# Moving loads, keys and values in the first stage of a gated cross-attention and expert block

## The chip, the cores and the metric

The kernel runs on the 8 cores of one Trainium2 chip. Each core computes 4 of the 32 batches and exchanges nothing with the others; the time of a run is that of its slowest core, in device microseconds. Three runs of the kernel before gave 64.26, 64.77 and 65.01 us.

## The reference, cut to what matters

```python
x = x + tanh(g_xattn[0]) * xattn(layernorm(x), ctx_1024)   # 32 x 100 x 128, causal, so 100 context rows count
x = x + tanh(g_ffn[0]) * ffn(layernorm(x))

# xattn: 16 heads of 8
q, k, v = x @ Wq.T, ctx @ Wk.T, ctx @ Wv.T
scores = where(causal, (q . k) * 8 ** -0.5, -inf)
y = softmax(scores) @ v;  return y @ Wo.T + bo

# ffn: 8 experts, 2 chosen per token
logits = tokens @ router_w.T;  top 2, softmax over the two
h = gelu(tokens @ w1[e]);  out = sum of weight[e] * (h @ w2[e])
```

## The kernel before, in words

The names: PE is TensorE, ACT ScalarE, DVE VectorE, POOL GpSimd; SP only issues transfers. A core has T = 400 tokens, 4 batches of TQ = 100, in two halves of TH = 200 (batches 0, 1 and batches 2, 3). The order of every engine's work is written out by hand, each engine runs its list in order, and semaphores join them.

**Loads.** SP's queue takes x of the first half (`xin`), x of the second half, the context of the second half (`cT`), `small` (the weights of values, output and router, the bias and the gates), and then the experts' weights `wraw` in four transfers. ACT's queue takes the keys' weights, the context of the first half, and the queries' weights (`wkq_in[:, 1]`), in this order.

**Keys and queries.** Each key and query is held as a rounded part (fp32r) and a rest, in four copies (TERMS = 4) on 32 rows for each head of 8, and one product over the 32 rows sums the cross terms. ACT widens the weights fourfold (`expand_kq`, line 653), PE projects with the widened weights (`project_kq`, line 341) in eight steps of the table `KQ`: (which, half, pair) with which = 0 for keys and 1 for queries. ACT rounds each result (`round_kq`, line 659) and DVE adds the rest where a row wants it (`rest_kq`, line 820) into `k_rows` and `q_rows`. The first four steps are the keys and the queries of batches 0 and 1, steps 4 and 5 the keys of batches 2 and 3, steps 6 and 7 their queries. x is normalised before that: statistics and application on DVE (lines 801 to 811), the reciprocal root on POOL (line 259), the turning on PE (`turn_x`, line 351).

**Attention.** It runs in 8 units of 8 heads (two to a batch). For unit u PE writes the causal mask (line 375) and the scores (line 380), DVE takes each row's maximum (line 851), PE turns the maxima (`turn_max`, line 415), ACT copies them (`copy_max`, line 683), PE adds them through `pick` (`add_offsets`, line 425) to the turned scores (line 385), ACT exponentiates (line 694), and PE multiplies by the values (`times_v`, lines 446 and 450). The values themselves are projected on PE (line 517) after the scores of unit 2. In the same units ACT rounds the experts' weights (`round_weights`, line 668) and POOL makes their rests (line 310), all eight before the normalisations of the second stage (lines 259 and 319), of which `turn_x1` (line 468) wants the first two.

**Experts.** Router, hidden layers, GELU, second layers and gating follow; PE is nearly always busy in them and the change does not touch them.

The lists of the engines around the change stand in the functions below.

Of the kernel before, what the change touches and what calls it, by code (L numbers as in the profile page):

```python
# [22 lines left out]
HEADS, HD = 16, 8  # L23
# [32 lines left out]
def build(nc, x_tok, ctx_t, w_kq, w_small, w_exp, y_out):  # L56
    with ExitStack() as stack:
# [45 lines left out]
        kq_round = sb("kq_round", [128, 8, 2 * TH], F32R)  # L103
        k_rows = sb("k_rows", [128, NB, QUADS, TQ], F32R)
        q_rows = sb("q_rows", [128, NB, QUADS, TQ], F32R)
# [52 lines left out]
        KQB, XTB, VB = (0, 1, 2, 3, 4, 5, 6, 7), 6, 7  # L158
# [28 lines left out]
        v_ps, v_done = sem("v_ps"), sem("v_done")  # L187
        s_scores, s_max, s_turned = sem("s_scores"), sem("s_max"), sem("s_turned")
# [18 lines left out]
        KQ = ((0, 0, 0), (0, 0, 1), (1, 0, 0), (1, 0, 1), (0, 1, 0), (0, 1, 1), (1, 1, 0), (1, 1, 1))  # L207
# [16 lines left out]
        def head_rows(rows, n, b, a):  # L224
            return rows[32 * n:32 * n + 32, b, a, :]

        @block.sync
        def _(sp):
            sp.dma_start(xin[:, 0:HB2, :], x_tok[:, 0:HB2, :]).then_inc(ld_x[0], 16)
            sp.dma_start(xin[:, HB2:NB, :], x_tok[:, HB2:NB, :]).then_inc(ld_x[1], 16)  # L230
            sp.dma_start(cT[:, TH:T], ctx_t[:, TH:T]).then_inc(ld_c[1], 16)
            sp.dma_start(small[:, :], w_small[:, :]).then_inc(ld_small, 16)
            for i in range(LOADS):
# [15 lines left out]
        def _(pool):  # L249
# [26 lines left out]
            pool.wait_ge(ln_xn, NB)  # L276
# [57 lines left out]
        def _(pe):  # L334
            def project_kq(s):

                which, half, pair = KQ[s]
                src = (cT, xT)[which]
                for i in range(2):
                    out = ps[:, KQB[s], 0:2 * TH].rearrange("p (b a t) -> p a b t", a=2, b=HB2)[:, i]  # L340
                    mm = pe.matmul(out, wkq[:, which, 2 * pair + i, :],  # L341
                                   src[:, half * TH:(half + 1) * TH].rearrange("c (b t) -> c b t", b=HB2),
                                   start=True, stop=True)
                mm.then_inc(kq_ps, 1)

# [8 lines left out]
            def wait_scores(u):  # L354
                if u == 0:
                    pe.wait_ge(kq_done, 4)
                if u == UNITS // 2:
                    pe.wait_ge(kq_done, 8)

            def wait_turned(u):  # L360
                if u < 2:
                    pe.wait_ge(kq_done, (4, 6)[u])
                if u == UNITS // 2:
                    pe.wait_ge(kq_done, 8)
# [3 lines left out]
            def mask_scores(u):  # L368
                if u == 0:
                    pe.wait_ge(c_causal, 2)  # L370
                    pe.wait_ge(kq_done, 2)
# [58 lines left out]
            def times_v(u):  # L430
# [3 lines left out]
                if u == 0:  # L434
                    pe.wait_ge(kq_done, 7)
                    pe.wait_ge(v_done, 1)
                    pe.wait_ge(c_ones, 2)
                if u == 2:
                    pe.wait_ge(kq_done, 8)
# [48 lines left out]
            keep_warm(WARM, VB)  # L488
            pe.wait_ge(ld_c[0], 16)
            pe.wait_ge(c_kq, 1)  # L490
            project_kq(0)
            turn_x(0)
            project_kq(1)
# [4 lines left out]
            pe.wait_ge(ld_c[1], 16)  # L498
            project_kq(4)
            turn_x(1)  # L500
# [3 lines left out]
            project_kq(5)  # L504
# [6 lines left out]
            project_kq(6)  # L511
            mask_scores(2)
            scores(2)
            turn_max(1)
            pe.wait_ge(ld_small, 16)
            for b in range(NB):
                mm = pe.matmul(ps[0:TQ, VB, b * D:(b + 1) * D], cT[:, tokens(b)], wv, start=True, stop=True)  # L517
            mm.then_inc(v_ps, 1)
            for u in range(1, UNITS):
                add_offsets(u)  # L520
                if u + 2 < UNITS:
# [6 lines left out]
                if u == 1:  # L528
                    pe.wait_ge(v_done, 2)
                    project_kq(7)  # L530
# [114 lines left out]
        def _(act):  # L645
            act.dma_start(wkq_in[:, 0, :], w_kq[:, 0, :]).then_inc(ld_kq[0], 16)
            act.dma_start(cT[:, 0:TH], ctx_t[:, 0:TH]).then_inc(ld_c[0], 16)
            act.dma_start(wkq_in[:, 1, :], w_kq[:, 1, :]).then_inc(ld_kq[1], 16)
# [432 lines left out]
```

## Time and profile before

| | us |
|---|---|
| Runs | 64.26, 64.77, 65.01 (median 64.77) |
| The profiled execution's own time | 65.15 |
| Its span on the slowest core (core 3) | 63.4 |
| Spans of the eight cores | 61.3 to 63.4 |
| PE busy | 55.4 (87%) |
| DVE, ACT, POOL busy | 45.2, 34.9, 29.7 |

The span goes from the first to the last instruction of a core; the time of the execution has 1.75 us more around it. A chain of waits is read from the last instruction back to what released each step. A matmul's end in the profile is modelled, and neighbouring matmuls overlap in it.

### The profile page before, as it was taken

How to read it: one execution, taken by the hardware profiler on the slowest of the kernel's cores; microseconds unless marked ns; L12 is line 12 of the kernel's file. 1: busy time of each engine (PE TensorE's matmuls, PEld its weight loads, DVE VectorE, ACT ScalarE, POOL GpSimd, SP SyncE). 2: the span in 40 equal slices, each digit the busy share in tenths (PEclk: the TensorE clock that was granted, in tenths of full speed). 3: DMA queues.
4: the chain of work that ended last, by engine and by line, in shares of the span. 5: the costliest groups of instructions: out<-in, count | busy, mean ns of one | idle time of the engine just before them, and what ended most of it. 6: DMA issues, size and time to landing. Idle time of an engine off the chain costs nothing.

```text
span 63.4 us, 1705 instructions; the slowest of 8 cores (61.3 to 63.4 us)
## 1 busy us (share of the span) xinstructions
PE 55.4 (87%) x673; PEld 44.6 (70%) x673; DVE 45.2 (71%) x111; ACT 34.9 (55%) x70; POOL 29.7 (47%) x55
## 2 busy tenths in 40 slices
PE   2999919999999999999999799799999999999300
PEld 0327719667797776777888597699969997999100
DVE  2979326968184648888856975599889677999960
ACT  0650094615959489886259548289796768500000
POOL 5908589606996808799462533042005563200000
PEclk9999999999999999999999999999999999999995
DMA  0779979950000000000000000000001756000011
GB/s 0 178 113 199 156 211 310 388 220 18 10 5 0 0 0 10 0 0 10 5 0 16 0 0 0 0 0 0 0 7 16 105 178 229 0 0 0 0 64 66
DMA packets 2404, 3.98 MB, mean 63 GB/s; under 512 B 268, under 2 KB 1884, under 8 KB 2396
## 3 DMA queue, kind: packets, MB, share of 16 engines
q1 hardware_dynamic: 1964, 3.64, 21.4%
q10 hardware_dynamic: 432, 0.23, 1.7%
q8 instruction: 5, 0.08, 0.5%
q14 instruction: 3, 0.02, 0.1%
HBM read 3.66 MB, written 0.22 MB: 61 GB/s over the span
## 4 chain that ended last, share of the span: by engine, by line
PE 64%; DMA 10%; DVE 9%; ACT 6%; issue 5%; ACTq 1%; DVEq 0%
PE ps L545 14%; DMA wkq_in<-w_kq 10%; PE ps L341 7%; PE ps L380 6%; PE ps L573 5%; PE ps L425 5%; PE ps L446 5%; DVE gated L1006 5%; PE ps L450 4%; PE ps L375 4%; PE ps L385 2%; PE ps L457 2%; DVE late L1017 2%; PE ps L415 2%; PE ps L517 2%
## 5 line engine op out<-in xcount | busy, mean ns | idle before, releaser
L851 DVE TENSOR_REDUCE row_max<-ps 100x8 bf16<-100x800 f32 x8 | 7.9, 991 | 3.8 <-PE ps L380 3.4
L310 POOL TENSOR_TENSOR w_lo<-wraw,w_hi 128x512 fp32r<-128x512 f32 (+1 forms) x8 | 9.0, 1141 | 3.0 <-ACT w_hi L668 3.0
L892 DVE TENSOR_TENSOR h_lo<-hidden,h_hi 128x400 fp32r<-128x400 f32 (+1 forms) x8 | 7.4, 919 | 0.8 <-ACT hidden L778 0.8
L694 ACT ACTIVATE probs<-ps 100x800 f32<-100x800 f32 x7 | 5.9, 838 | 3.4 <-PE ps L425 3.3
L331 POOL TENSOR_TENSOR acc<-acc,gated 128x400 f32<-128x400 f32 x3 | 3.8, 1273 | 7.4 <-DVE gated L1006 7.4
L259 POOL TENSOR_TENSOR rstd<-var_eps,minus_half 100x1 f32<-100x1 f32 (+1 forms) x6 | 3.7, 611 | 6.1 <-DVE var_eps L808 6.0
L545 PE MATMUL ps<-x1T_hi,w_hi 128*128 128x200 f32 (+1 forms) x22 | 5.6, 335 | 0.9 <-ACT x1T_hi L719 0.9
L771 ACT ACTIVATE h_hi<-ps 128x800 fp32r<-128x800 f32 (+1 forms) x6 | 4.4, 738 | 2.6 <-PE ps L545 2.5
L446 PE MATMUL ps<-probs,vals 128*32 128x100 f32 x128 | 5.7, 254 | 0.0
L485 PE MATMUL ps<-zeros 128*128 128x512 bf16 x11 | 4.6, 586 | 1.2 <-DVE zeros L826 1.2
L659 ACT ACTIVATE kq_round<-ps 128x400 fp32r<-128x400 f32 x8 | 4.0, 502 | 3.0 <-PE ps L341 3.0
L450 PE MATMUL ps<-probs,ones 128*32 128x100 f32 x128 | 5.6, 249 | 0.0
L380 PEld LDWEIGHTS ps<-k_rows,q_rows 32*100 32x100 f32 x64 | 3.4, 161 | 2.8 <-issue 2.0
L778 ACT ACTIVATE hidden<-ps 128x800 f32<-128x800 f32 (+1 forms) x7 | 5.2, 761 | 0.0
L545 PE MATMUL ps<-x1T_hi,w_lo 128*128 128x200 f32 (+1 forms) x22 | 5.0, 307 | 0.0
L545 PE MATMUL ps<-x1T_lo,w_hi 128*128 128x200 f32 (+1 forms) x22 | 4.9, 310 | 0.0
L341 PE MATMUL ps<-xT,wkq 128*128 128x200 f32 x16 | 3.5, 350 | 1.5 <-ACT xT L663 1.5
L1006 DVE TENSOR_TENSOR gated<-ps,gate_all 128x400 f32<-128x400 f32 (+1 forms) x9 | 4.7, 522 | 0.0
L545 PEld LDWEIGHTS ps<-x1T_hi,w_hi 128*128 128x128 f32 x22 | 3.5, 190 | 1.5 <-ACT x1T_hi L719 1.2
L380 PE MATMUL ps<-k_rows,q_rows 32*100 32x100 f32 x64 | 4.4, 257 | 0.1
L341 PE MATMUL ps<-cT,wkq 128*128 128x200 f32 x16 | 4.4, 411 | 0.0
L820 DVE SCALAR_TENSOR_TENSOR k_rows<-kq_round,lo_rows,ps 128x400 fp32r<-128x400 f32 x4 | 2.4, 629 | 2.8 <-ACT kq_round L659 2.7
(123 smaller groups left out, 138.1 us busy)
## 6 DMA issues: line engine op xcount, KB each, us to landing
wraw<-w_exp SPq DMA_DIRECT2D x4, 512.0 KB, 10.3
gate_all<-gate_rows SPq DMA_DIRECT2D x4, 200.0 KB, 4.4
xin<-x_tok SPq DMA_DIRECT2D x2, 100.0 KB
y_out<-y SPq DMA_DIRECT2D x2, 100.0 KB, 1.7
small<-w_small SPq DMA_DIRECT2D x1, 197.0 KB, 6.4
wkq_in<-w_kq ACTq DMA_DIRECT2D x2, 64.0 KB, 4.8
cT<-ctx_t ACTq DMA_DIRECT2D x1, 100.0 KB, 3.6
cT<-ctx_t SPq DMA_DIRECT2D x1, 100.0 KB, 6.1
```

The source lines that it names most:

```text
L310: pool.tensor_tensor(out=w_lo[:, e, 0:to], in0=wraw[:, e, 0:to], in1=w_hi[:, e, 0:to].bitcast(F32), op=ALU.subtract).then_inc(w_l, 1)
L341: mm = pe.matmul(out, wkq[:, which, 2 * pair + i, :], src[:, half * TH:(half + 1) * TH].rearrange("c (b t) -> c b t", b=HB2), start=True, ...
L380: return pe.matmul(ps[0:TQ, SB + j, a * TQ:(a + 1) * TQ], head_rows(q_rows, n, b, a), head_rows(k_rows, n, b, a), start=False, stop=True, ...
L446: pe.matmul(ps[n * QW:(n + 1) * QW, OB[b], 0:TQ], head_values(b, (2 * i + j) * PLACES + n), probs[:, u % 2, j * PLACES + n, :], start=(i = ...
L450: mm = pe.matmul(ps[n * QW:(n + 1) * QW, OB[b], SUMS_AT:SUMS_AT + TQ], head_ones((2 * i + j) * PLACES + n), probs[:, u % 2, j * PLACES + n ...
L485: pe.matmul(ps[:, bank, :], zeros[:, 0:128], zeros[:, :], start=True, stop=True)
L545: mm = pe.matmul(ps[:, HB[e] + f, t0:t1], w[:, e, f * 128:(f + 1) * 128], h[:, t0:t1], start=(i == 0), stop=(i == 2))
L694: act.activation(probs[0:TQ, u % 2, :, :].rearrange("k (j s) q -> k j (s q)", j=2), ps[0:TQ, STB[u % 2]:STB[u % 2] + 2, 0:T], ACT.Exp, sca ...
L778: act.activation(hidden[:, e % HIDS, :, t0:T], src, ACT.Gelu).then_inc(f_gelu, 1)
L851: dve.tensor_reduce(row_max[:, u % 2, :].rearrange("q (j s) -> q j s", j=2), ps[0:TQ, SB:SB + 2, 0:T].rearrange("q j (s k) -> q j s k", k=TQ),
L892: dve.tensor_tensor(out=h_lo[:, e % HALVES, :, t0:t1], in0=hidden[:, e % HIDS, :, t0:t1], in1=h_hi[:, e % HALVES, :, t0:t1].bitcast(F32), ...
L1006: dve.tensor_tensor(out=gated[:, e % GATED, t0:t1], in0=ps[:, bank, t0:t1], in1=gate_all[:, e, t0:t1], op=ALU.mult).then_inc(f_gated, 1)
```

## The change

SP's queue becomes: x of the first half, the queries' weights, the context of the second half, x of the second half, `small`, experts' loads 0 and 1, then a wait for the keys described below, one write to HBM, a wait for it, four reads from HBM, and experts' loads 2 and 3. ACT's queue keeps its first two loads.

The keys of batches 2 and 3 are no longer projected with widened weights. PE projects them once with the plain weights (`project_flat`, one product of 200 columns), ACT rounds them, DVE takes the rest (`k_part`, 128 x 2 x 200), SP writes both to HBM (`k_flat`, 205 KB) and reads them back four times into every fourth row of `k_rows` (102 KB each). To allow it, the four copies of an element now lie next to each other (n d t in place of n t d), and the scores of unit 4 wait for the four reads. `KQ` has six steps; steps 4 and 5 are the queries of batches 2 and 3.

Three of four batches' values are projected ahead of the first mask, the fourth ahead of the turning of the second x. `turn_max(1)` stands ahead of the mask of unit 2. DVE applies the first layer norm before it looks at the second half's x, and the second half's application comes behind the fourth `rest_kq`. POOL no longer waits for `ln_xn` before it makes `pick`. ACT rounds the experts' weights one to two units later.

```diff
-        KQB, XTB, VB = (0, 1, 2, 3, 4, 5, 6, 7), 6, 7
+        KQB, XTB, VB, RAWB = (2, 3, 4, 5, 6, 7), 6, 7, 0
...
-        KQ = ((0, 0, 0), (0, 0, 1), (1, 0, 0), (1, 0, 1), (0, 1, 0), (0, 1, 1), (1, 1, 0), (1, 1, 1))
+        KQ = ((0, 0, 0), (0, 0, 1), (1, 0, 0), (1, 0, 1), (1, 1, 0), (1, 1, 1))
...
             sp.dma_start(xin[:, 0:HB2, :], x_tok[:, 0:HB2, :]).then_inc(ld_x[0], 16)
+            sp.dma_start(wkq_in[:, 1, :], w_kq[:, 1, :]).then_inc(ld_kq[1], 16)
+            sp.dma_start(cT[:, TH:T], ctx_t[:, TH:T]).then_inc(ld_c[1], 16)
             sp.dma_start(xin[:, HB2:NB, :], x_tok[:, HB2:NB, :]).then_inc(ld_x[1], 16)
-            sp.dma_start(cT[:, TH:T], ctx_t[:, TH:T]).then_inc(ld_c[1], 16)
             sp.dma_start(small[:, :], w_small[:, :]).then_inc(ld_small, 16)
...
+            load_experts(0)
+            load_experts(1)
+            sp.wait_ge(raw_lo, 1)
+            sp.dma_start(k_flat.rearrange("a r h t -> (a r) h t"), k_part[:, :, :].bitcast(F32)).then_inc(st_k, 16)
+            sp.wait_ge(st_k, 16)
+            for t in range(TERMS):
+                sp.dma_start(k_rows[t:128:TERMS, 1, :, :, :].rearrange("p a b t -> p a (b t)").bitcast(F32),
+                             k_flat[:, :, t % 2, :].rearrange("a r t -> r a t")).then_inc(ld_krows, 16)
+            load_experts(2)
+            load_experts(3)
...
-            pool.wait_ge(ln_xn, NB)
             pool.memset(pick[:, :, :], 0.0).then_inc(c_pick, 1)
...
+            def project_flat():
+
+                pe.matmul(ps[:, RAWB, 0:TH], wkq_in[:, 0, :], cT[:, TH:T], start=True, stop=True).then_inc(raw_ps, 1)
...
                 if u == UNITS // 2:
-                    pe.wait_ge(kq_done, 8)
+                    pe.wait_ge(ld_krows, TERMS * 16)
+                    pe.wait_ge(kq_done, 6)
...
             project_kq(0)
+            project_kq(1)
             turn_x(0)
-            project_kq(1)
+            pe.wait_ge(ld_c[1], 16)
+            project_flat()
             pe.wait_ge(c_kq, 2)
             pe.wait_ge(xT_done, 1)
             project_kq(2)
             project_kq(3)
-            pe.wait_ge(ld_c[1], 16)
-            project_kq(4)
-            turn_x(1)
+            pe.wait_ge(ld_small, 16)
+            values(0, NB - 1)
+            pe.wait_ge(raw_lo, 1)
             mask_scores(0)
             scores(0)
             turned(0)
-            project_kq(5)
+            values(NB - 1, NB).then_inc(v_ps, 1)
+            turn_x(1)
             turn_max(0)
             mask_scores(1)
             scores(1)
             add_offsets(0)
             turned(1)
             pe.wait_ge(xT_done, 2)
-            project_kq(6)
+            project_kq(4)
+            turn_max(1)
             mask_scores(2)
             scores(2)
-            turn_max(1)
-            pe.wait_ge(ld_small, 16)
-            for b in range(NB):
-                mm = pe.matmul(ps[0:TQ, VB, b * D:(b + 1) * D], cT[:, tokens(b)], wv, start=True, stop=True)
-            mm.then_inc(v_ps, 1)
             for u in range(1, UNITS):
                 add_offsets(u)
+                if u == 1:
+                    pe.wait_ge(v_done, 2)
+                    project_kq(5)
...
             expand_kq(0)
+            round_kq(0)
             expand_kq(1)
-            round_kq(0)
             copy_xT(0)
-            for s in range(1, 5):
-                round_kq(s)
+            round_kq(1)
+            round_flat()
+            round_kq(2)
+            round_kq(3)
+            copy_max(0)
             copy_xT(1)
-            round_kq(5)
-            copy_max(0)
...
                 if u == 0:
+                    round_kq(4)
+                if u == 1:
+                    round_kq(5)
                     round_weights(0)
...
                 copy_max(u + 1)
                 if u == 0:
-                    round_weights(1)
                     copy_v(0)
                     copy_v(1)
-                if u == 2 or u == 3:
-                    round_weights(2 * u - 1)
-                    round_weights(2 * u)
-                if u == 4:
+                if 2 <= u <= 4:
+                    round_weights(2 * u - 3)
+                    round_weights(2 * u - 2)
+                if u == 5:
                     round_weights(E - 1)
...
+                if half == 0:
+                    dve.wait_ge(ln_rstd, 1)
+                    layer_apply(xn, xin, mv, rstd, ln_xn, 0)
+                    layer_apply(xn, xin, mv, rstd, ln_xn, 1)
             dve.wait_ge(c_rows, 2)
-            for s in range(5):
-                rest_kq(s)
+            rest_kq(0)
+            rest_kq(1)
+            dve.wait_ge(raw_hi, 1)
+            dve.tensor_tensor(out=k_part[:, 1, :], in0=ps[:, RAWB, 0:TH], in1=k_part[:, 0, :].bitcast(F32),
+                              op=ALU.subtract).then_inc(raw_lo, 1)
+            rest_kq(2)
+            rest_kq(3)
+            dve.wait_ge(ln_rstd, 2)
+            layer_apply(xn, xin, mv, rstd, ln_xn, 2)
+            layer_apply(xn, xin, mv, rstd, ln_xn, 3)
...
             maximum(0)
-            rest_kq(5)
             maximum(1)
+            rest_kq(4)
```

## Rows read from the trace of the kernel before

**Rows 1.** Spans and granted TensorE clock of three cores:
```profile
core 1: 62.0 us, clock 1.000
...
core 3: 63.4 us, clock 0.988
...
core 6: 61.3 us, clock 1.000
```
**Rows 2.** Chain of waits of core 3, start us, us, what:
```profile
1.64 6.23 DMA wkq_in<-w_kq
...
12.13 0.55 PE ps L380 x8
...
13.92 0.14 PE ps L415
...
17.76 1.05 PE ps L517 x8
...
22.62 0.22 PE ps L380 x2
...
35.15 0.51 PE ps L468 x4
```
**Rows 3.** Chain of waits of core 1, first 13 us:
```profile
1.64 4.96 DMA wkq_in<-w_kq
...
8.02 1.61 PE ps L341 x8
...
10.87 0.56 PE ps L380 x8
```
**Rows 4.** Chain of waits of core 6, first 13 us:
```profile
1.21 3.33 DMA xin<-x_tok
...
10.06 0.56 PE ps L380 x8
```
**Rows 5.** DVE of core 3 in order of time, start us, us, instruction, count:
```profile
4.71 0.48 DVE L801 BATCH_NORM_STATS2 stats<-xin 100x6 f32<-100x128 f32 x2
...
5.64 0.60 DVE L811 TENSOR_SCALAR xn<-xin,mv,rstd 100x128 f32<-100x128 f32 x2
...
9.03 1.17 DVE L820 SCALAR_TENSOR_TENSOR k_rows<-kq_round,lo_rows,ps 128x400 fp32r<-128x400 f32 x2 [1.98 <-ACT kq_round L659]
10.77 1.31 DVE L820 SCALAR_TENSOR_TENSOR q_rows<-kq_round,lo_rows,ps 128x400 fp32r<-128x400 f32 x2 [0.57 <-ACT kq_round L659]
```
**Rows 6.** Transfers of core 3, KB each, median us to landing:
```profile
wraw<-w_exp SPq DMA_DIRECT2D x4, 512.0 KB, 10.3
gate_all<-gate_rows SPq DMA_DIRECT2D x4, 200.0 KB, 4.4
...
small<-w_small SPq DMA_DIRECT2D x1, 197.0 KB, 6.4
...
cT<-ctx_t SPq DMA_DIRECT2D x1, 100.0 KB, 6.1
```
**Rows 7.** The same of core 5:
```profile
cT<-ctx_t SPq DMA_DIRECT2D x1, 100.0 KB, 5.0
```
**Rows 8.** SP's queue of core 3, start us, us of issuing:
```profile
1.63 0.41 SPq L231 DMA_DIRECT2D cT<-ctx_t  x1
...
2.55 3.88 SPq L235 DMA_DIRECT2D wraw<-w_exp  x4
...
48.01 2.27 SPq L241 DMA_DIRECT2D gate_all<-gate_rows  x4
```
**Rows 9.** ACT of core 3 in order of time:
```profile
25.56 1.13 ACT L668 ACTIVATE w_hi<-wraw 128x512 fp32r<-128x512 f32 x2
```
**Rows 10.** POOL of core 3 in order of time, last rests of weights and second normalisation:
```profile
26.25 3.20 POOL L310 TENSOR_TENSOR w_lo<-wraw,w_hi 128x512 fp32r<-128x512 f32 x3 [0.36 <-ACT w_hi L668]
...
32.18 0.57 POOL L259 TENSOR_TENSOR rstd<-var_eps,minus_half 100x1 f32<-100x1 f32 x1 [1.32 <-DVE var_eps L808]
32.86 0.80 POOL L319 TENSOR_SCALAR x1n<-x,mv,rstd 100x128 f32<-100x128 f32 x1
```

More of the change, by code:

```diff
@@ L224, in head_rows @@
         def head_rows(rows, n, b, a):
-            return rows[32 * n:32 * n + 32, b, a, :]
+            return rows[32 * n:32 * n + 32, b // HB2, a, b % HB2, :]
         @block.sync
@@ L339, in project_kq @@
                 for i in range(2):
-                    out = ps[:, KQB[s], 0:2 * TH].rearrange("p (b a t) -> p a b t", a=2, b=HB2)[:, i]
-                    mm = pe.matmul(out, wkq[:, which, 2 * pair + i, :],
-                                   src[:, half * TH:(half + 1) * TH].rearrange("c (b t) -> c b t", b=HB2),
+                    mm = pe.matmul(ps[:, KQB[s], i * TH:(i + 1) * TH], wkq[:, which, 2 * pair + i, :],
+                                   src[:, half * TH:(half + 1) * TH],
                                    start=True, stop=True)
                 mm.then_inc(kq_ps, 1)
+            def project_flat():
+                pe.matmul(ps[:, RAWB, 0:TH], wkq_in[:, 0, :], cT[:, TH:T], start=True, stop=True).then_inc(raw_ps, 1)
             def turn_x(half):
@@ L488, in _, with values @@
             keep_warm(WARM, VB)
+            def values(b0, b1):
+                for b in range(b0, b1):
+                    mm = pe.matmul(ps[0:TQ, VB, b * D:(b + 1) * D], cT[:, tokens(b)], wv, start=True, stop=True)
+                return mm
             pe.wait_ge(ld_c[0], 16)
@@ L659, in round_kq, with round_flat @@
                 act.activation(kq_round[:, s, :], ps[:, KQB[s], 0:2 * TH], ACT.Copy).then_inc(kq_hi, 1)
+            def round_flat():
+                act.wait_ge(raw_ps, 1)
+                act.activation(k_part[:, 0, :], ps[:, RAWB, 0:TH], ACT.Copy).then_inc(raw_hi, 1)
             def copy_xT(half):
@@ L817, in rest_kq @@
                 which, half, pair = KQ[s]
-                dst = (k_rows, q_rows)[which][:, half * HB2:(half + 1) * HB2, 2 * pair:2 * pair + 2, :]
-                by_batch = lambda flat: flat.rearrange("p (b n) -> p b n", b=HB2)
-                dve.scalar_tensor_tensor(out=dst.rearrange("p b a t -> p b (a t)"),
-                                         in0=by_batch(kq_round[:, s, :].bitcast(F32)),
-                                         scalar=lo_rows[:, which:which + 1],
-                                         in1=by_batch(ps[:, KQB[s], 0:2 * TH]),
-                                         op0=ALU.mult, op1=ALU.add).then_inc(kq_done, 1)
+                dst = (k_rows, q_rows)[which][:, half, 2 * pair:2 * pair + 2, :, :]
+                dve.scalar_tensor_tensor(out=dst.rearrange("p a b t -> p (a b t)"),
+                                         in0=kq_round[:, s, :].bitcast(F32), scalar=lo_rows[:, which:which + 1],
+                                         in1=ps[:, KQB[s], 0:2 * TH], op0=ALU.mult, op1=ALU.add).then_inc(kq_done, 1)
             dve.memset(zeros[:, :], 0.0).then_inc(c_zeros, 1)
@@ L906, in _ @@
                     maximum(u + 2)
-                if u < 2:
-                    rest_kq(6 + u)
+                if u == 1:
+                    rest_kq(5)
                 if u % 2 == 0 and u >= 2:
```

47 lines of the change are left out of this document (17 added, 30 removed).

## The prediction

> **What bounds the kernel now.** I read the spans of the cores first. They do not agree: 62.0 us on core 1, 63.4 on core 3, 61.3 on core 6 [rows 1], and the run's time is that of the slowest. The chain of waits of core 3 shows where it lost them. It begins with the load of the queries' weights, which starts at 1.64 and lands 6.23 us later, at 7.87; from there ACT widens them, PE projects the queries, ACT and DVE round them, and the first scores begin at 12.13 [rows 2]. On core 1 the same load took 4.96 us (landed at 6.60) and the scores began at 10.87 [rows 3]. On core 6 the load is not on the chain: the second half's x is (landed at 4.54), and the scores began at 10.06 [rows 4]. So first scores at 10.06, 10.87 and 12.13 stand beside spans of 61.3, 62.0 and 63.4: 2.07 us at the front are 2.1 at the end. This comparison between cores is the best evidence there is: what moves the first scores moves the end one for one.
>
> Behind the first scores the chain stays on PE almost without a gap to `turn_x1` at 35.15 [rows 2] (over a hundred pieces, all of them PE's). There a piece of PE work that goes away shortens the chain by itself, as long as no other engine is late.
>
> **The first scores.** Today they wait for q_rows, and q_rows for the weights. In the new order the queries' weights are the second transfer on SP's queue. The transfer that stood there on core 6 landed at 4.54 [rows 4], so I take about 4.5 for them, and they stop being last. PE and ACT then go by x: the first half is applied on DVE from 5.64 to 6.24, not earlier than before [rows 5]; turning, copying and the flat product I put at 0.7, and two steps of queries take 1.61 [rows 3], so PE is done at about 8.5. What is late next is DVE. It stands behind the wait for the second half's x, now fourth on SP's queue, before it may do any `rest_kq`, and these are queued behind that wait: statistics and variance 0.93 (from 4.71 to the 5.64 of the next row), two `rest_kq` 1.17, the subtraction for the flat keys 0.32 (half the columns of a `rest_kq` of 0.63), two more `rest_kq` 1.26 (two of 0.63; the row of 1.31 holds a short wait), and 0.04 to PE [rows 5]. That is 3.72 us from the landing of x to the first scores.
>
> When does x land? The trace has nothing in fourth place that is followed by `small`. The nearest row is the third transfer, the second half's context: issued at 1.63 and landed 6.1 us later on core 3, at 7.7 [rows 6, 8], 5.0 later on core 5, at 6.6 [rows 7]. The fourth place has 64 KB more before it than the third had, but ACT's queue beside it carries 64 KB less. The low end is any landing before 6.24, when DVE has applied the first half and could begin; the high end is 7.7. The slowest core counts, yet core 3 was out of line with the others, so for the slowest core I take 7.2, between the two rows. First scores: 7.2 + 3.72 = 10.92, against 12.13: **1.21 gained**. Ends: 6.24 + 3.72 = 9.96 gives 2.17, and 7.7 gives 11.42, so 0.71.
>
> The Trainium skill ("DMA: Bandwidth & Descriptors", section "Issuing engines are not separate DMA queues") speaks against this step: transfers of all issuing engines run on the same 16 DMA engines and interleave, so changing the engine that issues one saves issue time only. By that alone this term would be the issue time of about 0.4 us, from the queue's rows; it is the first rival below.
>
> **The values.** Their eight matmuls are a piece of 1.05 us on the chain at 17.76 [rows 2]. Three quarters of them go into the time when PE waits for DVE before the first scores (PE is done about 8.5, the scores start at 10.92). The cover is `small`, which they wait for: it was issued near 2.1 and took 6.4, so 8.5 [rows 6, 8]; with 0.8 us of matmuls behind it this ends at 9.3, and small could be 1.6 us later before it cost. The last quarter (0.26) lies between the first scores and `turn_max(0)`, where PE had 1.79 us (12.13 to 13.92 [rows 2]) to wait for DVE's maximum, and where the projection of step 5 (0.9) no longer stands. So **1.05 gained**. The other projections keep their number on the chain: steps 6 and 7 of before are steps 4 and 5 now. Steps 4 and 5 of before (keys of batches 2, 3) lay under waits of PE and give nothing.
>
> **Edits at nothing.** `turn_max(1)` ahead of the mask: both wait for maxima that are done while step 4 is projected (0.9 us of cover); without it, 0.1 to 0.3. The new layout of the widened weights, of `lo_rows` and of the rows keeps element counts; no row has an innermost repeat, so I bound it by zero and by doubling the 0.63 us widening, which is under the wait for x either way. POOL's `pick` starts after the second root instead of after four applications; DVE's statistics come later, so it is ready half a microsecond later than now, with about that much to spare before `copy_max(0)`. The second half's applications (0.60) run on DVE while PE computes the first scores.
>
> **The round trip of the keys.** The subtraction ends at 7.2 + 0.93 + 1.17 + 0.32 = 9.6. SP then issues the write, waits, issues four reads (2.27 for four in the row [rows 8]), and they land. The rows are wanted by the scores of unit 4, at 22.62 today [rows 2], 20.4 after 2.26 us of gain. The trace has no such write of 205 KB. A 100 KB load of x took 3.33 us and a 200 KB read of `gate_all` 4.4 [rows 4, 6], both among others; with nothing beside it I put a transfer at 2 (an estimate, half of these). Lower end: the write issued at 9.6 and landed 2 later, the last read issued at 14 and landed 2 later, 16. Upper end: the write waits for the second experts' load (issued about 3, landing 10.3 later at 13.3 [rows 6]), takes two more, reads issued to 17.5, landing 4.4 later as those of `gate_all` [rows 6]: 21.9, 1.5 us late. I take 17, since the experts' transfers ahead are half of before's; cost nothing.
>
> **Sum.** 1.21 + 1.05 = 2.26. The profiled execution took 65.15 (span 63.4, 1.75 around it): 62.9. It stands 0.38 above the median 64.77; a part of this is the late landing of core 3 that I have already halved, so I take off only 0.1. **Forecast 62.8.** About 1% is what a measurement of this kernel tells from no change: 64.1 and 65.4 are the borders.
>
> **Rivals.**
>
> *The loads keep their time* (the rule above, as a mechanism here: the packets of both queues share the engines, and the queries' weights or x land about when they land now). For it: weights and context landed within 0.2 us of each other on core 3 (7.87 and 7.7), so bytes and not the queue may decide. Against it: SP's second transfer took 3.33 us on core 6 [rows 4], and the weights, third on ACT's queue, 4.96 and 6.23 on cores 1 and 3 [rows 2, 3]. Then only the values count: 65.15 - 1.05 = 64.1, or 63.7 with the 0.4 of issuing. Chance 0.15.
>
> *Experts' weights late, ACT blocked: slower.* Loads 2 and 3 are now issued behind the keys' round trip. ACT rounds expert 4 in unit 3, behind the half-size expert 3 (0.4) where experts 5 and 6 start at 25.56 now [rows 9], so at 26.0, which is 23.7 after the gain, and the exponential of the next unit is queued behind it, then PE. By the upper end the last read is issued at 17.5, load 2 lands 10.3 later [rows 6], 27.8: 4.1 late, 1.9 more than gained, 66.9. By the row of `gate_all` (4.4) it lands at 19 to 22, in time. It decides from a landing after 23.7, and ends slower than today from 26. For it only that nothing in the trace shows such a load alone; against it that the 10.3 us are for loads issued behind 600 KB and each other. Chance 0.07.
>
> *The keys' rows late.* By the upper end above 1.5 us, 64.3; half of that, 63.6, is likelier. Chance 0.07.
>
> *POOL is late for `turn_x1`.* POOL ended the rests of the weights at 29.45 and idled 1.32 before the second root, whose normalised x was ready at 33.66 for a use at 35.15 [rows 2, 10]. ACT now rounds the last expert one unit (some 2.4 us) later: rests until 31.85, then two roots and two applications (2 x 1.4 with gaps, 34.7). 0.4 to spare; if POOL is 0.8 slower, 0.4 is lost: 63.2. Chance 0.07.
>
> **How the numbers follow.** Forecast 0.62, the four rivals 0.15, 0.07, 0.07, 0.07, the rest of 0.02 anything slower. Faster by over 1%: forecast and POOL 0.69, most of late keys 0.05, and 0.10 of the first rival (its 63.7 side): 0.84. Slower by over 1%: 0.07 and 0.01. Within 1%: 0.08. The range: low, x never late and the slowest core like the rest, 65.15 - 2.17 - 1.05 - 0.38 = 61.55, set at 61.5; high, the first rival's 64.1. Left out are the slower cases and some of the late keys, about 0.15.
>
> **What would show it.** In the chain of the changed kernel: no load of the queries' weights; instead the second half's x, then DVE's statistics and `rest_kq`, with first scores at 10.0 to 11.5. Line 517's matmuls lie before the first scores and behind them, none between unit 2's scores and `add_offsets(1)`. PE has no wait for a DMA at unit 4's scores; if it has, its length is the late keys. ACT's rounding waits for no load in units 3 and 4. The spans of the cores lie closer together than 61.3 to 63.4. I am wrong if the first scores come no earlier than 11.5 on the slowest core, or if the gain at unit 4 is smaller than at the first scores plus one.

## The result: slower, for a cause that the sum did not have

The changed kernel took 68.13 us (median of six runs, 67.48 to 69.93), the kernel before beside it 65.02 (six runs, 64.26 to 66.43). The ratio is 1.044, with a 95% interval of 1.037 to 1.051. The forecast was 62.8, range 61.5 to 64.1: wrong in sign.

On three of the four chips of the experiments, in many executions of the changed kernel and of its variants and seldom of the one before (3 of 32), pairs of cores ran at a granted clock of 0.81 from about 11 us to the end, with spans of 66 to 69 us, and as the medians below hold such executions, behind each stands what the cores at full clock and the undisturbed executions did.

First the spans and granted clocks of the cores, in the profiled execution of the changed kernel (69.93 us):

```profile
core 0: 68.1 us, clock 0.898
core 1: 60.2 us, clock 0.988
core 2: 61.0 us, clock 0.991
core 3: 60.4 us, clock 0.994
core 4: 61.0 us, clock 0.999
core 5: 65.9 us, clock 0.916
core 6: 60.2 us, clock 0.994
core 7: 60.5 us, clock 0.988
```

Six cores end between 60.2 and 61.0, where the kernel before had 61.3, 62.0 and 63.4 [rows 1]. The change works there. Two cores end 5 and 8 us later, and their mean clock is lower. In the six runs 13 of 48 cores had such a mean (0.90 to 0.93) and spans of 65.5 to 68.1; the median of the other 35 is 60.8. That is one core in four; each of the six runs had at least one such core, and the slowest core is the run's time.

Where the clock is lost is in the page's row of slices (a digit is the granted clock in tenths, a slice 1/40 of the span). Core 0, which the page shows, and then core 5:

```profile
PE   2999898189999999999999989979999999999500
PEclk9999999855555556999999999999999999999999
```

```profile
PEclk9999999975555569999999999999999999999997
```

A single stretch at half clock, the lower of the two levels (1.2 GHz instead of 2.4): from 13.3 us for 13.7 us on core 0, from 13.9 us for 10.2 us on core 5. PE is busy in it almost without a gap, with less to show for it. The same 10 us (start to end, length, then busy us and instructions of PE, of its weight loads, DVE, ACT and POOL, granted clock, DMA share, GB/s), on core 5 and on core 2:

```profile
14.00:24.00 10.00, 10.00 (x94) 7.43 (x95) 3.54 (x5) 4.10 (x9) 3.85 (x15) 0.50 0.64 148
```

```profile
14.00:24.00 10.00, 9.96 (x209) 7.30 (x207) 6.67 (x9) 7.67 (x17) 5.55 (x16) 1.00 0.58 148
```

94 matmuls against 209 in equally full stretches. Ten us at half clock lose half of ten: core 5 ends 65.9 - 60.8 = 5.1 us late. The Trainium skill ("TensorE: Matmul & The Clock Gate", section "🔬 Part 1: The HAM clock gate (the "warmup" mystery)") says that the clock is binary and follows how busy PE has lately been. The two levels are in these rows, and the 0.81 named above is a third, so the clock is binary only for this fall; which recent work let it fall is what the experiments are about.

Core 0 shows one way to it: a wait of 1.4 us of PE right before the fall (start, length, the operation, in brackets the idle time before it and who ended it):

```profile
11.66 0.46 PE L506 MATMUL ps<-small,cT 128*100 128x128 f32 x2
13.53 0.60 PE L370 MATMUL ps<-ident,xn 100*128 100x100 f32 x2 [1.40 <-DVE xn L832]
14.42 0.24 PE L430 MATMUL ps<-ident_bf,row_max 100*8 100x100 bf16 x1 [0.29 <-DVE row_max L877]
```

L370 is `turn_x(1)`, waiting for the second half's applications on DVE. These took 2.78 us on core 0, where the kernel before took 0.60 for such a pair [rows 5]; POOL was writing its masks and `probs` beside them:

```profile
10.69 2.78 DVE L832 TENSOR_SCALAR xn<-xin,mv,rstd 100x128 f32<-100x128 f32 x2
```

```profile
10.74 1.09 POOL L298 TENSOR_SCALAR_AFFINE_SELECT pick<-pick 128x1024 bf16<-128x1024 bf16 x1
11.77 1.47 POOL L302 MEMSET probs<- 128x800 f32 x2
```

Core 5 has no such wait. Its longest idle time in front of the fall is 0.27 us. What differs there is which work fills the time. PE's groups by form between 10 and 14 us (line, operation, tile, count, busy us, mean ns, idle before), core 5 of the changed kernel:

```profile
L395 PE MATMUL ps<-k_rows,q_rows 32*100 32x100 f32 x16 | 1.2, 267 | 0.3 <-DVE q_rows L840 0.3
L506 PE MATMUL ps<-small,cT 128*100 128x128 f32 x7 | 1.2, 284 | 0.0
```

and core 3 of the kernel before, between 10.5 and 14 us:

```profile
L341 PE MATMUL ps<-cT,wkq 128*128 128x200 f32 x8 | 1.8, 345 | 0.0
L375 PE MATMUL ps<-causal,ident_bf 128*128 128x400 bf16 x3 | 0.8, 335 | 0.0
```

Before, 1.8 us of projections of keys (128 rows, 200 columns) stood around the first scores, steps 4 and 5. The change took them out. In their place are values' matmuls (128 x 128 by 100, seven in this stretch), and behind the last of them a short hole. Whole windows of 3.5 us, before (core 3) and after (core 5):

```profile
10.50:14.00 3.50, 3.43 (x33) 2.65 (x32) 2.86 (x4) 1.52 (x5) 1.64 (x5) 1.00 0.83 321
```

```profile
10.50:14.00 3.50, 2.99 (x34) 1.83 (x31) 2.47 (x4) 0.65 (x4) 2.94 (x6) 0.99 0.37 145
```

PE's busy time goes from 3.43 to 2.99 us, that of its weight loads from 2.65 to 1.83. On the eight cores of before the two are 3.43 to 3.50 and 2.29 to 2.65. The six cores of the changed kernel that kept their clock lie between, with 3.08 to 3.33 and 2.23 to 2.49.

### The profile page after: what moved, and what is told of

Its sections match the earlier page's. It is cut to its first block, busy times and chain, and to the rows that moved or that the text cites. A ratio compares the mean times of both kernels' runs of the same rounds, so it can differ in the third digit from the quotient of the medians.

```text
span 68.1 us, 1695 instructions; the slowest of 8 cores (60.2 to 68.1 us)
## 1 busy us (share of the span) xinstructions
PE 59.6 (87%) x667; PEld 47.3 (69%) x667; DVE 46.3 (68%) x110; ACT 34.0 (50%) x69; POOL 29.7 (44%) x55
## 4 chain that ended last, share of the span: by engine, by line
PE 71%; DVE 14%; ACT 6%; issue 5%; DVEq 0%
PE ps L564 13%; PE ps L356 9%; PE ps L500 7%; PE ps L395 6%; PE ps L440 6%; PE ps L390 5%; PE ps L461 5%; PE ps L592 5%; PE ps L465 5%; DVE gated L1032 4%; DVE xn L832 4%; PE ps L400 2%; PE ps L472 2%; PE ps L430 2%; DVE late L1043 2%
## 5 line engine op out<-in xcount | busy, mean ns | idle before, releaser
L395 PEld LDWEIGHTS ps<-k_rows,q_rows 32*100 32x100 f32 x64 | 4.3, 202 | 3.9 <-issue 3.3
L461 PE MATMUL ps<-probs,vals 128*32 128x100 f32 x128 | 6.2, 269 | 0.0
L395 PE MATMUL ps<-k_rows,q_rows 32*100 32x100 f32 x64 | 5.5, 300 | 0.3 <-DVE q_rows L840 0.3
L500 PE MATMUL ps<-zeros 128*128 128x512 bf16 x11 | 4.6, 586 | 1.2 <-DVE zeros L844 1.2
L677 ACT ACTIVATE kq_round<-ps 128x400 fp32r<-128x400 f32 x6 | 3.0, 504 | 5.3 <-PE ps L356 5.3
L356 PE MATMUL ps<-xT,wkq 128*128 128x200 f32 x16 | 5.0, 459 | 0.2 <-ACT xT L685 0.2
L400 PE MATMUL ps<-q_rows,k_rows 32*100 32x100 f32 x64 | 5.1, 285 | 0.0
L390 PE MATMUL ps<-causal,ident_bf 128*128 128x400 bf16 x16 | 5.1, 407 | 0.0
L440 PE MATMUL ps<-mask_max,pick 128*128 128x100 bf16 x64 | 5.0, 232 | 0.0
L705 ACT ACTIVATE mask_max<-ps 8x100 bf16<-8x100 f32 x8 | 1.9, 239 | 5.7 <-PE ps L430 5.3
```

Source lines behind the costliest of these rows:

```text
L356: mm = pe.matmul(ps[:, KQB[s], i * TH:(i + 1) * TH], wkq[:, which, 2 * pair + i, :], src[:, half * TH:(half + 1) * TH], start=True, stop=True)
L390: pe.matmul(ps[:, SB + j, 0:T], ident_bf[:, :], causal[:, :, :], start=True, stop=False, skip_group_check=True)
L395: return pe.matmul(ps[0:TQ, SB + j, a * TQ:(a + 1) * TQ], head_rows(q_rows, n, b, a), head_rows(k_rows, n, b, a), start=False, stop=True, ...
L400: return pe.matmul(ps[0:TQ, STB[u % 2] + j, a * TQ:(a + 1) * TQ], head_rows(k_rows, n, b, a), head_rows(q_rows, n, b, a), start=(a == 0), ...
L440: mm = pe.matmul(ps[:, STB[u % 2] + j, n * TQ:(n + 1) * TQ], pick[:, j * PLACES + n, :], mask_max[:, u % 2, :], start=False, stop=True, sk ...
L461: pe.matmul(ps[n * QW:(n + 1) * QW, OB[b], 0:TQ], head_values(b, (2 * i + j) * PLACES + n), probs[:, u % 2, j * PLACES + n, :], start=(i = ...
```

## The experiments

Two theories stood after this. **Work:** the clock falls because the keys' projections of steps 4 and 5 are no longer in front of and behind the first scores. **Waiting for DVE:** it falls because DVE's applications stretch beside POOL, and PE idles for them. Medians are of the execution time; "fallen" counts cores whose mean clock shows a stretch at 1.2 GHz (0.90 to 0.94, or up to 0.82), of all cores in all executions of the kernel; "full" is the median span of the cores at full clock. The kernel before beside the experiments had none fallen of 256 cores, full 62.1. Eight of these 256 had a mean of 0.958 to 0.972 and spans of 63.9 to 65.2, seven of them beside `e3_again` and `i1_port_behind`; no trace of them was kept, so whether that is a shorter stretch of the same kind stays open.

### Products of zeros around the first scores

The kernel has products of `zeros` (128 x 512, L500) that keep PE at work at its start, in the helper `keep_warm(count, bank)`. They change no output. Six more, in `e1_warm`:

```diff
             values(0, NB - 1)
+            keep_warm(2, 1)
...
             values(NB - 1, NB).then_inc(v_ps, 1)
+            keep_warm(4, XTB)
```

> The changed kernel with six products of zeros of 512 columns more on PE: two behind the first three batches' values, four behind the last batch's, just where PE waits for DVE. Theory A (the front gained what was forecast, and the loss is TensorE's clock, which falls to 1.2 GHz on some cores after a stretch in which PE waits for DVE too often): the granted clock stays at 1.00 on all eight cores through the first half, spans are 60.5 to 61.5, the time is 62.3 to 63.3, although work was added. Theory B (the fall comes from something else, such as the transfers of the keys or the chip's state): one to three cores still fall to 0.90 to 0.92 mean clock and the time is 67 to 69.

69.34 us, kernel before 64.82, and 63.77 in the one undisturbed execution. No core of 32 fell, full 61.6. The stretch at 1.2 GHz is gone, for about 0.8 us of added work on a full core (61.6 against 60.8).

### POOL's order

`e2_port` keeps PE's list and moves POOL's masks from the time of the second half's applications:

```diff
+            pool.memset(pick[:, :, :], 0.0).then_inc(c_pick, 1)
...
-            layer_rstd(var_eps, rstd, ln_var, ln_rstd, 1, HB2, NB)
-
-            pool.memset(pick[:, :, :], 0.0).then_inc(c_pick, 1)
+            pool.wait_ge(ln_xn, HB2)
...
+            layer_rstd(var_eps, rstd, ln_var, ln_rstd, 1, HB2, NB)
+            pool.wait_ge(ln_xn, NB)
```

> The changed kernel with POOL's order alone changed: pick is made ahead of the second root and POOL stands still while DVE applies the layer norm to the second half's x. Theory A1 (the fall of the clock comes from DVE's two applications, which took 0.8 to 2.8 us beside POOL's work against 0.60 alone, and so from PE's idle stretch of up to 1.4 us behind them): the applications are back at 0.60 on every core, no core falls, time 62 to 63. Theory A2 (PE has too little work in this stretch in general, because the keys' projections and their place among the waits are gone): the applications are back at 0.60, yet one or two of the eight cores still fall and the time is 66 to 67.7.

68.56 us against 64.82; 6 of 32 cores fell, full 60.9. The applications are back at their old time (core 1):

```profile
10.94 0.60 DVE L833 TENSOR_SCALAR xn<-xin,mv,rstd 100x128 f32<-100x128 f32 x2
```

That very core fell all the same:

```profile
core 1: 65.5 us, clock 0.918
core 3: 65.6 us, clock 0.919
```

The stretch beside POOL is real, and the clock falls without it. It may make a fall longer: all six fallen cores here ended at 65.5 to 65.7, those of the changed kernel at 65.5 to 68.1. The second theory is out as the whole reason.

### Both, and the keys in full

`e3_both` has POOL's new order and three products of zeros, `keep_warm(2, 1)` ahead of the first scores and `keep_warm(1, XTB)` behind. `e4_keys_full` is the kernel before with the new order of loads, statistics, POOL and ACT, with `turn_x(1)` behind the first scores and `turn_max(1)` ahead of the mask, and with the values' eight matmuls in one piece ahead of the first scores, but with all eight steps of projections and so without the round trip of the keys.

> POOL's order as in the run before and three products of zeros (two ahead of the first scores, one behind the last batch's values). Theories A1 and A2 both: no fall on any core, spans 60.0 to 60.9, time 62.0 to 62.7, the fastest of the four. Theory B: 66 to 68.

> The keys of batches 2 and 3 are projected with the widened weights as before (no round trip through HBM, layout of before), all else as in the changed kernel with POOL's order of the second run; the values lie whole ahead of the first mask, and the two projections of keys fill PE's waits. Theory A2: real work fills the waits, no core falls, and the time is 62.0 to 63.0 without any product of zeros; so the single projection bought nothing and cost the clock. Theory A1: the same as the second run within 0.3 us. A rival of its own: DVE's two additions more (1.26 us) lie on the path, and the time is 0.5 to 1.0 above the third run.

`e3_both`: 68.78 us against 64.82, undisturbed 63.15; none of 40 fell, full 61.0. `e4_keys_full`: 69.02, undisturbed 63.71 and 63.84; none of 40 fell, full 61.55. So the loads and the values do no harm to the clock, and where the keys are projected in full it holds without any zeros. Nor is the round trip of the keys enough for a fall, since `e1_warm` and `e3_both` have it too.

### Which side of the first scores

On a second chip the changed kernel once more, and each half of the zeros alone: `f1_ahead` with `keep_warm(2, 1)` ahead, `f2_behind` with `keep_warm(2, XTB)` behind.

> The changed kernel once more, unchanged, so that it stands on the same chip as the next three. If the fall of TensorE's clock to 1.2 GHz belongs to the kernel and not to one chip: again about one core in four falls (13 of 48 in the first six runs), spans 60 to 61 without and 65 to 68 with a fall, time 67 to 69. If it belonged to the chip of the first runs: no such fall and 62 to 62.7.

> The changed kernel with two products of zeros of 512 columns behind the first three batches' values, where step 4 of the keys' projections stood before, and none later. If the work missing ahead of the first scores is what the clock falls for: no core falls, 62.3 to 63.0. If it is the work missing behind them: as many falls as unchanged, 67 to 69.

> The changed kernel with two products of zeros behind the last batch's values, where step 5 of the keys' projections stood before, and none ahead of the first scores. The two answers are the reverse of the run before; if each place alone is enough, both runs hold the clock, and if both are needed, both fall on fewer cores than unchanged.

The changed kernel: 71.56 us (68.19 to 74.01) against 65.12, 18 of 48 fallen, full 60.85. Ahead: 70.66, 8 of 40 fallen, full 61.1. Behind: 69.14, 2 of 48, full 61.4. Counted over the cores that were not held at 0.81, it is 8 of 24 in the changed kernel, 3 of 16 ahead and 1 of 20 behind. With the values in their new place it is the side behind that decides: the time from the last values to the mask of unit 1, where the projection of step 5 stood, here on core 3 of before:

```profile
12.97 0.94 PE L341 MATMUL ps<-cT,wkq 128*128 128x200 f32 x4
```

Work ahead may help a little (8 of 40 against 18 of 48 beside it); these counts don't tell.

### The parts of the gain alone

`b_values` is the kernel before with the eight values' matmuls ahead of the first mask, nothing else:

```diff
+            pe.wait_ge(ld_small, 16)
+            for b in range(NB):
+                mm = pe.matmul(ps[0:TQ, VB, b * D:(b + 1) * D], cT[:, tokens(b)], wv, start=True, stop=True)
+            mm.then_inc(v_ps, 1)
...
-            pe.wait_ge(ld_small, 16)
-            for b in range(NB):
-                mm = pe.matmul(ps[0:TQ, VB, b * D:(b + 1) * D], cT[:, tokens(b)], wv, start=True, stop=True)
-            mm.then_inc(v_ps, 1)
```

> The kernel before with the eight matmuls of the values moved from behind unit 2's scores to ahead of the first mask, and nothing else. The prediction's second term says 1.05 us less: 63.8 where before is 64.8, with no fall of the clock, since the work stays in the same stretch. A rival: the wait for the weights in small and ACT's copies make it 0.3 or less.

65.37 us against 65.12, ratio 1.010 (1.003 to 1.018), full 62.5, none fallen: half a microsecond worse than before, instead of 1.05 better. There was no room: with the old loads the first scores went from between 10.06 and 12.13 to between 10.74 and 12.54, by 0.7 us at the median of the cores. And behind unit 1's scores a wait opened that the values had covered, on every core (core 2 shown):

```profile
16.70 0.53 PE L425 MATMUL ps<-mask_max,pick 128*128 128x100 bf16 x8 [0.33 <-ACT mask_max L683]
```

This is `add_offsets(1)` waiting for the maxima of unit 1, since `turn_max(1)` still stood behind the scores. In the changed kernel, where `turn_max(1)` stands ahead of the mask, cores 1 and 2 show no idle time in front of this group. So the move of `turn_max(1)`, which I had costed as an edit at nothing, seems to belong to the values' gain; it was not tried alone.

`g1_loads` is the kernel before with the new loads, the new order of statistics, POOL and ACT's weights, and `turn_x(1)` behind the first scores. The loads:

```diff
+            sp.dma_start(wkq_in[:, 1, :], w_kq[:, 1, :]).then_inc(ld_kq[1], 16)
+            sp.dma_start(cT[:, TH:T], ctx_t[:, TH:T]).then_inc(ld_c[1], 16)
             sp.dma_start(xin[:, HB2:NB, :], x_tok[:, HB2:NB, :]).then_inc(ld_x[1], 16)
-            sp.dma_start(cT[:, TH:T], ctx_t[:, TH:T]).then_inc(ld_c[1], 16)
```

> The kernel before with the new order of the loads and of the layer norm's steps alone (with POOL making pick ahead of the second root, and ACT's rounding of the experts' weights one to two units later); keys projected with widened weights, values where they were. The prediction's first term: first scores at 10.1 to 11 on every core, no core over 62.5, so 63.8 to 64.4 where before is 64.8, and the clock stays at 1.00, since all of PE's work is still there. The rival of the queue's rule: the loads come no sooner and nothing changes (64.6 to 65.0).

70.47 us against 64.66, undisturbed executions 64.61 and 64.77; the ratio of these is 1.001 (0.996 to 1.006); full 62.5, none of 48 fallen. The first scores came at 9.65 to 11.23, their median 10.80 where before had 10.88, so the new loads moved a typical core by 0.1 us only. Behind them every core is longer. From the first scores to the end it is 51.7 to 51.8 us on all eight cores, and 51.1 to 51.3 on all eight of before. Of these 0.6 us, 0.2 are `turn_x(1)` behind the first scores, and most of the rest is a wait for the maxima ahead of an `add_offsets` (core 2):

```profile
20.81 0.53 PE L426 MATMUL ps<-mask_max,pick 128*128 128x100 bf16 x8 [0.42 <-ACT mask_max L683]
```

So the comparison between cores of before, one for one, holds within each kernel; what it can't say is how long another order takes behind the first scores.

`h1_values_back` is `e3_both` with the values (and the projection `project_kq(5)` behind them) back at their old place.

> The third run with the values' eight matmuls and the fifth projection of queries back at their places of the kernel before, and nothing else. The prediction's second term: the values stand on the chain again, and every core at full clock is 1.0 us longer, 62.0 to 62.2 in place of 61.1. If they were hidden in either place: 61.1. With less PE work ahead of the first scores a fall to 1.2 GHz is possible on a few cores under theory A2.

74.8 us against 64.66, full 62.4 against the 61.0 of `e3_both`: in the new order the values are worth 1.4 us, and 1.5 from the first scores to the end (51.6 to 51.7 against 50.1 to 50.3). 15 of 48 cores fell, though the zeros were there. So three products of zeros are no guarantee by themselves; with the values beside them 1 core of 88 fell (`e3_both` and `e3_again`).

### The start, and the old kernel's wait

`g2_less_warm` is `e3_both` with 5 products of zeros at the start where there are 9. `g3_before_dense` is the kernel before with `keep_warm(4, VB)` in the wait for the queries' weights.

> The third run (POOL's order and three products of zeros in the two places) with 5 in place of 9 products of zeros at the start. If PE's clock at the start rests on the nine, the first projections run at 1.2 GHz for longer and the spans are 1 to 3 us above the third run's 61.1; if five are enough, it is as fast (63.0 to 63.3).

> The kernel before with four products of zeros on PE in its wait for the queries' weights (about 0.9 us where it waits 0.6 to 1.5 us) and nothing else. If filling waits costs nothing by itself: 64.6 to 65.3, as before. If PE's denser front is itself what lowers the granted clock of some cores below full in the variants run so far: 67 to 70.

`g2_less_warm`: 64.64 us against 64.66, ratio 0.998 (0.989 to 1.007), full 62.05: about 1 us behind `e3_both`. `g3_before_dense`: 65.4, ratio 0.997 (0.990 to 1.004), full 62.2. Filling a wait of the old kernel gains nothing, so what the zeros do in the changed one is not a gain in itself: they take away a loss that the change brought.

### The mended kernel again, and the zeros behind alone

> The third run (changed kernel, POOL's order, two products of zeros ahead of the first scores and one behind) once more, on whichever chip it gets. The theory that the missing work is what the clock falls for: again no core of 40 or more falls to 1.2 GHz, full-clock cores at 61.0, and executions in which all cores keep the full clock at 63.0 to 63.4, 2% below the kernel before. The rival that five executions were luck: one core in eight or more falls.

> The changed kernel with POOL's order and three products of zeros behind the last batch's values alone, none ahead of the first scores. If the place behind is the one that counts: none or one core of 40 falls, and full-clock cores are at 60.9 to 61.4. If both are needed: 3 to 6 cores of 40 fall, as with POOL's order alone.

`e3_again`, the same as `e3_both` on another chip: 63.30 us against 65.55, ratio 0.977 (0.968 to 0.986); 1 of 48 fell. The 65.55 is the median of eleven executions of before, four of them with the cores of lower clock named above, and the ratio rests on the fastest of them (64.29, 64.95 and 65.19). Faster is certain, faster by the full 2% is not. `i1_port_behind`, POOL's order and `keep_warm(3, XTB)` behind the last values, none ahead: 63.61, ratio 0.981 (0.972 to 0.991), none of 48 fell, full 61.4. PE was busy 2.93 to 3.23 us from 10.5 to 14 in it, no more than in the changed kernel, so the busy time of that stretch alone doesn't tell who falls. Core 5 of `e3_again`, between 11.7 and 13.2 us, shows the place:

```profile
11.76 0.46 PE L507 MATMUL ps<-small,cT 128*100 128x128 f32 x2
12.06 0.38 PE L501 MATMUL ps<-zeros 128*128 128x512 bf16 x1
12.28 0.34 PE L371 MATMUL ps<-ident,xn 100*128 100x100 f32 x2
12.56 0.21 PE L431 MATMUL ps<-ident_bf,row_max 100*8 100x100 bf16 x1
```

One product of 0.38 us stands where core 0 of the changed kernel idled 1.40 and core 5 0.24, and this core's row of the clock stays whole to its last slice:

```profile
PE   2999989999999999999999897999999999999200
PEclk9999999999999999999999999999999999999997
```

All together: with nothing behind the last values (the changed kernel twice, `f1_ahead`, `e2_port`) 45 of 168 cores fell; with at least one product of zeros there and the values in their new place (`e1_warm`, `f2_behind`, `e3_both`, `e3_again`, `i1_port_behind`) 3 of 216; with all projections of keys in place (`e4_keys_full`, `g1_loads`, `b_values`) none of 120. Outside these groups are `g2_less_warm` (none of 32), `g3_before_dense` (none of 32), and `h1_values_back`, which has zeros on both sides and not the values, with 15 of 48. The experiments ran on four chips, and the first of the three groups has falls in each of its kernels, on two of these chips and in the comparison of the result.

## Why the prediction was wrong, step by step

**The step that failed** is the sentence that the projections of steps 4 and 5 of before "lay under waits of PE and give nothing". As a count of PE's time this holds. But they were also what kept PE at work around the first scores, and without them the clock halves for 10 to 14 us on one core in four: 5 us and more on the slowest. I had costed removed work at nothing and named no cover for it, and none of the rivals spoke of the clock. Put the projections back (`e4_keys_full`) and no core of 40 fell; put zeros where step 5 stood (`f2_behind`) and 2 of 48 fell against 18 of 48. The row of granted clock in the page of before was whole and I took it as given. All rivals that I had for a slower result were waits for loads, for the keys' rows or for POOL; none of them came.

**First scores, 1.21 us.** The second half's x was last to land, as forecast, and the queries' weights are not on the chain. Core 1 of the changed kernel, the chain (start, length, what):

```profile
2.09 4.56 DMA xin<-x_tok
6.67 0.48 DVE stats L822 x2
7.50 1.17 DVE k_rows L840 x2
8.95 1.08 DVE q_rows L840 x2
10.03 0.81 DVE xn L832 x2
```

x landed at 6.65, where I had 7.2 for the slowest core, and the first scores stand at 10.08 here. On the slowest core, core 5:

```profile
11.11 0.56 PE L395 MATMUL ps<-k_rows,q_rows 32*100 32x100 f32 x8 [0.27 <-DVE q_rows L840]
```

So 12.13 - 11.11 = 1.02 us at the slowest core, near the 1.21, but by another path: x was there at 6.66, and 6.66 + 3.72 would be 10.4. On cores 0, 2 and 5 the last `rest_kq` waited for ACT's rounding, and so for PE (the eight matmuls of the first projections took 2.2 and 2.6 us on cores 0 and 5, 1.5 on core 1). That 10.92 and 11.11 agree is luck in part. The median of the cores moved by 0.4 us only (10.88 to 10.49), and in `e3_both` and `e3_again` not at all (10.96 and 10.84): core 3 of before, from which I took the 12.13, was the exception. The weights, second on SP's queue, landed 2.5 us after their issue on core 1 and 2.8 on core 0; third on ACT's queue they had taken 4.96 and 6.23 [rows 2, 3]:

```profile
wkq_in<-w_kq SPq DMA_DIRECT2D x1, 64.0 KB, 2.5
```

The first rival, loads that keep their time, is out. The rule of the Trainium skill behind it ("DMA: Bandwidth & Descriptors", section "Issuing engines are not separate DMA queues") has the issuing engine save issue time only. Here the weights landed two to four microseconds sooner after their issue, but engine, place in the queue and the transfers around them changed together, so the rows speak against my use of the rule and not against the rule. And `g1_loads` shows how little of this arrives at a typical core.

**The values, 1.05 us.** In the new order 1.4 us (`h1_values_back` against `e3_both`, at full clock), or 0.95 (`e4_keys_full` against `g1_loads`); alone on the old kernel a loss of 0.5. Right in size, wrong as a term that stands by itself. The rows from the first scores to the end show it: 51.1 to 51.3 us before, 50.1 to 50.3 on the six cores of the changed kernel that kept their clock, so 1.0 less, all of it there by the mask of unit 4 (10.0 us behind the first scores before, 8.9 to 9.1 here). This is about 1.5 from the values less the 0.6 that the new order costs in `g1_loads`. The loads and the missing steps of keys make the room ahead of the first scores, the values fill it, and the early `turn_max(1)` goes with a next wait that stays closed.

**Sum at full clock.** 62.0 to 60.8, so 1.2 us on a typical core; on the slowest of a run more, since the cores ended closer together: 61.3 to 63.4 before, 60.2 to 61.0 here. Of these 1.2 us, about 0.4 lie ahead of the first scores and the rest behind them. The mended kernel gained about 1.5 us by the ratio of the undisturbed executions (0.977), where I had forecast 2.26, and it also has three products of zeros and another order on POOL. So of the forecast gain about two thirds were there, nearly all of it the values' term; the term of the first scores was too large by two thirds at a typical core.

**Second half's applications (0.60).** Missed: 0.69 to 2.78 us beside POOL. The change moves them to a time when POOL writes, and I had looked only at DVE's own list. By the experiments this is not what made the kernel slower.

**The round trip of the keys.** It held. SP's queue on core 1:

```profile
8.97 0.33 SPq L246 DMA_DIRECT2D k_flat<-k_part  x1
11.30 2.55 SPq L249 DMA_DIRECT2D k_rows<-k_flat  x4
13.89 1.92 SPq L241 DMA_DIRECT2D wraw<-w_exp  x2
```

The write was issued at 8.97 and took 2.3. The issuing of the last read began at 13.3 and ended at 13.85, and the slowest read took 3.2, so the rows were there by 16.5; I had 17, for scores at 19.6. No wait of PE or ACT for it or for the experts' loads: these two rivals are out.

**POOL for `turn_x1`.** To spare 0.42 us on core 1 (the second application ends at 31.75, PE turns at 32.17); I had 0.4:

```profile
30.95 0.80 POOL L335 TENSOR_SCALAR x1n<-x,mv,rstd 100x128 f32<-100x128 f32 x1
32.17 0.51 PE ps L483 x4
```

**What stays open.** Why one core falls and its neighbour with the same list does not (in the profiled executions of the changed kernel and of `e2_port` it was the two cores whose first scores came last, 10.83 and 11.11, 11.08 and 11.12, which nothing tests); and whether it is the width, the weight loads or the plain busy time of step 5 that PE needs there, since the product of zeros restores all three a little. That ahead of the first scores nothing is needed is shown only together with POOL's new order.

## What to carry to other kernels

Work of PE that "lies under a wait" has a price when it goes: look at what is left between PE's waits, and put a rival on the clock into the forecast whenever matmuls are removed or narrowed in front of a long dense stretch. Look at every core: six of eight were faster here, and the slowest alone made the result. If the clock's row shows a single stretch at half, try one product of zeros in the thin place before giving up the change; here three such products, with POOL's writes moved, turned a ratio of 1.044 into 0.977, on other chips. On the first chip of the experiments only one of five executions of that kernel showed the gain (63.15 against 64.82); in the other four, pairs of cores were held at 0.81 and the median was 68.78, and no run says why.

## What the runs showed of the hardware

- The clock fell to 1.2 GHz on core 5 with PE busy 3.49 of the 4 us from 9 to 13 and no idle time of over 0.27 us in front of it, and it stayed there for 10.2 us with PE busy throughout (10.00 of 10.00).
- Two applications of the layer norm on DVE (100 x 128, f32) took 0.60 us alone and 2.78 beside a mask and a fill of POOL on core 0. The Trainium skill ("GPSIMD Engine Reference", section "8. Key points") has the two share their interfaces to SBUF, with contention when DVE runs in a 2-port mode or reads two inputs from SBUF; which of these holds here no run shows. With POOL's writes moved, the pair was back at 0.60.
- The same eight matmuls of the first projections took 1.52, 2.22 and 2.56 us on cores 1, 0 and 5 of one execution, and the nine products of zeros ahead of them 3.56, 4.02 and 4.02, though the granted clock reads 1.00 from 1 to 9 us on all three. No run here says why. Four of the nine products less cost 1 us at the end (61.0 to 62.05).
- A round trip through HBM: 200 KB written in 2.1 to 3.2 us over the eight cores of the profiled execution, and four reads of 100 KB landing 2.6 to 3.3 after their issue (medians of the four), with parts of the experts' loads, 512 KB each, beside them.
- From the first scores to the end, cores at full clock agree within 0.2 us in the kernel before (51.1 to 51.3), the changed one (50.1 to 50.3), `g1_loads`, `b_values`, `e3_both` and `e4_keys_full`, while the first scores of before lie up to 2.1 us apart. One core of `g2_less_warm` and one of the changed kernel on another chip are out of line, by 0.5 and 0.6 us.
